# Token transposes of the last three passes moved from TensorE to DMA in a fused SSM and gated-FFN kernel

### Which function is being tuned?

```python
# L0_attn: B, L, D = 4, 4096, 2048; 32 complex states
Bu = einsum('bld,nd->bln', u, B_bar)
xs = associative_scan(a1*a2, a2*b1 + b2)        # along the tokens
y  = 2*real(einsum('bln,dn->bld', xs, C_tilde)) + D*u
# L0_ffn: HID = 5632, weights (wq - 128) * scale
h  = silu(qlinear(x, wq_gate)) * qlinear(x, wq_up)
f  = qlinear(h, wq_down)
x = x + layernorm(L0_attn(layernorm(x)))
x = x + layernorm(L0_ffn(layernorm(x)))
```

### Which lines change?

From the third pass on (`QD = 2`), the transposes of both kinds are no longer TensorE instructions with a ScalarE copy behind them, but DMA transposes from SBUF to SBUF that SyncE's queue issues between its loads and stores; all that waited for the copies waits for the DMA's semaphore. The slot of the input product, and with it the back half of the layer, is one later in these passes, and the offset of slots to steps in them is 3 in place of 4. The first pieces of the down weights are issued up to a step later. Gate weights are loaded as soon as the gate product that read their buffer is done (`g_mm`), where both halves waited for the up product (`u_mm`).

```diff
-FRONT = {4: (0, 1, 2, 3, 5, 6, 9, 10), 2: (0, 1, 2, 3)}
-BUS = {4: (5, 7, 10, 14), 2: (5, 7)}
-BACK = {4: (11, 15, 19, 23), 2: (11, 15)}
-OFF = (0, 4, 4, 4)
+FRONT = ((0, 1, 2, 3), (0, 1, 2, 3, 5, 6, 9, 10),
+         (0, 1, 2, 3, 5, 6, 9, 10), (0, 1, 2, 3, 5, 6, 9, 10), (0, 1, 2, 3))
+BUS = ((5, 7), (5, 7, 10, 14), (6, 8, 11, 15), (6, 8, 11, 15), (6, 8))
+BACK = ((11, 15), (11, 15, 19, 23), (12, 16, 20, 24), (12, 16, 20, 24),
+        (12, 16))
+QD = 2
+OFF = (0, 3, 3, 3)
-WD0_ISSUE = ((33, 35, 37, 40), (36, 38, 40, 42), (36, 38, 40, 42),
-             (29, 32, 35, 38), ())
+WD0_ISSUE = ((33, 35, 37, 40), (37, 39, 40, 42), (37, 39, 40, 42),
+             (30, 33, 36, 39), ())
...
+        def transpose_a(q, j):
+            fi = fi0(q) + j
+            blk = fi // 2
+            q_.wait_ge(a_app, fi + 1)
+            if blk >= 2:
+                q_.wait_ge(bu_mm, blk - 1)
+            if q >= 2 and j < 4:
+                q_.wait_ge(res_ok, OT[q - 2] + NO[q - 2])
+            q_.dma_start_transpose(
+                t1T[blk % 2].rearrange("p (k t) -> p k t", k=16)[
+                    :, :, (fi % 2) * 128:(fi % 2) * 128 + 128],
+                t1buf[fi % 2][:, :]).then_inc(t1t_in[fi % 4], 16)
+
+        def transpose_x(q, k):
+            q_.wait_ge(xn_ok, OT[q] + k + 1)
+            if k == 0 and q >= 2:
+                q_.wait_ge(res_ok, OT[q - 2] + NO[q - 2])
+            q_.dma_start_transpose(
+                xnt[q % 2][:, 0:16 * PASS[q]].rearrange(
+                    "p (k t) -> p k t", k=16)[
+                    :, :, k * 128:k * 128 + 128],
+                xnbuf[:, :]).then_inc(xnt_in, 16)
...
-            if p + 1 < NP:
+            if p + 1 < QD:
                 for j in range(4, 2 * NO[p + 1]):
                     u_tile(p + 1, j)
                 for k in range(NO[p + 1]):
                     x1_store(p + 1, k)
+            elif p + 1 < NP:
+                transpose_a(p + 1, 0)
+                transpose_a(p + 1, 1)
+                for j in range(2, 2 * NO[p + 1]):
+                    if 4 <= j + 2 < 2 * NO[p + 1]:
+                        u_tile(p + 1, j + 2)
+                    transpose_a(p + 1, j)
+                for k in range(NO[p + 1]):
+                    x1_store(p + 1, k)
+                    transpose_x(p + 1, k)
...
                 if hb + RING[p] < HB:
+                    g.wait_ge(g_mm, p * HB + hb + 1)
+                    gate_weights(p, hb + RING[p])
                     g.wait_ge(u_mm, p * HB + hb + 1)
-                    weights(p, hb + RING[p])
+                    up_weights(p, hb + RING[p])
...
             if fi >= 2:
-                s_.wait_ge(tp_mm, 2 * tj["a", fi - 2] + 2)
+                if fi - 2 < fi0(QD):
+                    s_.wait_ge(tp_mm, 2 * tj["a", fi - 2] + 2)
+                else:
+                    s_.wait_ge(t1t_in[(fi - 2) % 4], t1t_count(fi - 2))
...
-            t.wait_ge(tp_ev, 2 * tj["a", 2 * blk + 1] + 2)
+            if q < QD:
+                t.wait_ge(tp_ev, 2 * tj["a", 2 * blk + 1] + 2)
+            else:
+                for fi in (2 * blk, 2 * blk + 1):
+                    t.wait_ge(t1t_in[fi % 4], t1t_count(fi))
...
-            t.wait_ge(tp_ev, 2 * jobs_through(p))
+            if p < QD:
+                t.wait_ge(tp_ev, 2 * jobs_through(p))
+            else:
+                t.wait_ge(xnt_in, xnt_count(OT[p] + NO[p] - 1))
```

More of the change, by code:

```diff
@@ L32 @@
 RING = tuple(4 if n == 256 else 2 for n in PASS)
-FRONT = {4: (0, 1, 2, 3, 5, 6, 9, 10), 2: (0, 1, 2, 3)}
-BUS = {4: (5, 7, 10, 14), 2: (5, 7)}
-BACK = {4: (11, 15, 19, 23), 2: (11, 15)}
-LASTSLOT = {4: 32, 2: 24}
-OFF = (0, 4, 4, 4)
-WD0_ISSUE = ((33, 35, 37, 40), (36, 38, 40, 42), (36, 38, 40, 42),
-             (29, 32, 35, 38), ())
-WD0_CONV = ((38, 40, 42, 44), (39, 41, 43, 44), (39, 41, 43, 44),
-            (33, 36, 39, 42), ())
+FRONT = ((0, 1, 2, 3), (0, 1, 2, 3, 5, 6, 9, 10),
[3 more added lines that the diff above has]
+        (12, 16))
+LASTSLOT = (24, 32, 34, 34, 26)
+QD = 2
+OFF = (0, 3, 3, 3)
+WD0_ISSUE = ((33, 35, 37, 40), (37, 39, 40, 42), (37, 39, 40, 42),
+             (30, 33, 36, 39), ())
+WD0_CONV = ((38, 40, 42, 44), (40, 42, 44, 44), (40, 42, 44, 44),
+            (34, 37, 40, 43), ())
 DGS = ((0, 1, 2, 3),) * 4 + ((3, 0, 1, 2),)
@@ L214, in build_program @@
     wd_in = [sem(f"wd_in{i}") for i in range(4)]
+    t1t_in = [sem(f"t1t_in{i}") for i in range(4)]
+    xnt_in = sem("xnt_in")
     konst, signs, skip_ok = sem("konst"), sem("signs"), sem("skip_ok")
@@ L269, in build_program, with t1t_count, xnt_count @@
     tj = {}
-    for q in range(NP):
-        for s in range(LASTSLOT[NO[q]] + 1):
+    for q in range(QD):
+        for s in range(LASTSLOT[q] + 1):
             for j in range(2 * NO[q]):
-                if s == FRONT[NO[q]][j] + 3:
+                if s == FRONT[q][j] + 3:
                     tj["a", fi0(q) + j] = len(tj)
             for k in range(NO[q]):
-                if s == BACK[NO[q]][k] + 8:
+                if s == BACK[q][k] + 8:
                     tj["x", OT[q] + k] = len(tj)
+    def t1t_count(fi):
+        return 16 * sum(1 for f in range(fi0(QD), fi + 1)
+                        if f % 4 == fi % 4)
+    def xnt_count(go):
+        return 16 * (go + 1 - OT[QD])
     wuse = {}
@@ L425, in emit_gpsimd, with gate_weights @@
         g.dma_start(drep[:, :], d_in["drep"]).then_inc(d_rep_in, 16)
-        def weights(p, hb):
+        def gate_weights(p, hb):
             b, n = wuse[p, hb]
@@ L430, in weights, with up_weights @@
                 wg_in[b], 16)
+        def up_weights(p, hb):
+            b, n = wuse[p, hb]
             g.dma_start(wub[b][:, :], d_in["wu"][hb, :, :]).then_inc(
                 wu_in[b], 16)
+        def weights(p, hb):
+            gate_weights(p, hb)
+            up_weights(p, hb)
         def skip_term(go):
@@ L473, in emit_gpsimd @@
                     for k in range(NO[p + 1]):
-                        at = (FRONT[NO[p + 1]][front_of(k)] + 3 if k < 2
-                              else BACK[NO[p + 1]][k - 2] + 5)
+                        at = (FRONT[p + 1][front_of(k)] + 3 if k < 2
+                              else BACK[p + 1][k - 2] + 5)
                         if s == at:
@@ L481, in emit_gpsimd @@
                     if r == 0:
-                        g.wait_ge(tp_mm, 2 * jobs_through(p + 1))
+                        if p + 1 < QD:
+                            g.wait_ge(tp_mm, 2 * jobs_through(p + 1))
+                        else:
+                            for j in range(4):
+                                fi = fi0(p + 1) + 2 * NO[p + 1] - 4 + j
+                                g.wait_ge(t1t_in[fi % 4], t1t_count(fi))
+                            g.wait_ge(xnt_in, xnt_count(
+                                OT[p + 1] + NO[p + 1] - 1))
                         g.wait_ge(xn_ok, OT[p + 1] + NO[p + 1])
@@ L550, in evac_a @@
                 s_.wait_ge(bu_mm, blk - 1)
-            if q >= 2 and j < 4:
-                s_.wait_ge(res_ok, OT[q - 2] + NO[q - 2])
             for h in range(2):
@@ L563, in evac_x @@
             n = tj["x", OT[q] + k]
-            if k == 0 and q >= 2:
-                s_.wait_ge(res_ok, OT[q - 2] + NO[q - 2])
             for h in range(2):
@@ L575, in step @@
         def step(q, s, late):
-            no, fr, bk = NO[q], FRONT[NO[q]], BACK[NO[q]]
+            no, fr, bk = NO[q], FRONT[q], BACK[q]
             if not late:
@@ L601, in step @@
                         s_.wait_ge(x_nm, go + 1)
-                        if go >= 1:
+                        if 1 <= go <= OT[QD]:
                             s_.wait_ge(tp_mm, 2 * tj["x", go - 1] + 2)
+                        elif go > OT[QD]:
+                            s_.wait_ge(xnt_in, xnt_count(go - 1))
                         s_.activation(xnbuf[:, :],
@@ L607, in step @@
                                       bias=nm_x[go % 2]).then_inc(xn_ok, 1)
-            else:
+            elif q < QD:
                 for j in range(2 * no):
@@ L627, in l4_apply @@
                           bias=bi4[:, ti:ti + 1]).then_inc(l4_app, 1)
-        for s in range(LASTSLOT[NO[0]]):
+        for s in range(LASTSLOT[0]):
             step(0, s, False)
@@ L728, in insert @@
         def insert(q, s, half):
-            no, fr, bk, bu = NO[q], FRONT[NO[q]], BACK[NO[q]], BUS[NO[q]]
+            no, fr, bk, bu = NO[q], FRONT[q], BACK[q], BUS[q]
             if s == 3 and half == 0:
@@ L735, in insert @@
                         carry(q, b)
-                for j in range(2 * no):
+                for j in range(2 * no if q < QD else 0):
                     if s == fr[j] + 3:
@@ L741, in insert @@
                 for k in range(no):
-                    if s == bk[k] + 8:
+                    if s == bk[k] + 8 and q < QD:
                         transposes(q, tj["x", OT[q] + k], xnbuf, xn_ok,
@@ L806, in emit_tensor @@
                             t.wait_ge(carry_ok, blk0(p + 1) + NO[p + 1])
```

(3 more changed lines are left out.)

### Where does the old version spend its time?

How to read it: one execution, slowest core, us unless ns; L and a number is a source line. 1 busy time by engine, 2 the same in 40 slices (tenths; PEclk the granted TensorE clock), 3 DMA queues, 4 the chain that set the end, 5 groups by cost and what they waited for, 6 DMA issues and landing times.

```text
span 2083.0 us, 28664 instructions; the slowest of 8 cores (2068.0 to 2083.0 us)
## 1 busy us (share of the span) xinstructions
PE 1960.9 (94%) x11056; PEld 1059.9 (51%) x11056; DVE 717.3 (34%) x1121; ACT 530.6 (25%) x582; POOL 355.6 (17%) x546
## 2 busy tenths in 40 slices
PE   2589999999999999999999999999999999979996
PEld 2378864455444444445444444445444444558852
DVE  5656424343531232253441222252321122221124
ACT  4386400364331000165342000052231000021101
POOL 2033220131311100012221200012112200013300
PEclk9699999999999999999999999999999999989998
DMA  7577996654465543474445634274456443299854
GB/s 242 171 285 262 348 347 235 248 197 142 172 222 190 209 146 132 162 283 162 167 177 201 253 148 158 111 263 140 161 203 223 173 178 139 88 338 323 306 212 174
DMA packets 87251, 431.83 MB, mean 207 GB/s; under 512 B 10064, under 2 KB 10064, under 8 KB 66512
## 3 DMA queue, kind: packets, MB, share of 16 engines
q0 software_dynamic: 74448, 340.82, 46.0%
q1 hardware_dynamic: 12672, 89.18, 11.5%
HBM read 226.80 MB, written 33.55 MB: 125 GB/s over the span
## 4 chain that ended last, share of the span: by engine, by line
PE 85%; DMA 6%; DVE 3%; issue 2%; ACT 2%; DVEq 0%; SPq 0%; ACTq 0%; POOL 0%; POOLq 0%
PE ps L815 29%; PE ps L775 26%; PE ps L787 26%; DMA arena<-wg 3%; PE ps L679 2%; DMA out<-arena 2%; PE ps L695 2%; DVE arena L960 1%; DMA arena<-by 1%; DMA arena<-x1sp 1%; DMA arena<-wu 1%; PE ps L723 1%; PE ps L725 1%; DVE arena L1072 0%; ACT L641 0%
## 5 line engine op out<-in xcount | busy, mean ns | idle before, releaser
L775 PE MATMUL ps<-arena 128*128 128x512 bf16 (+1 forms) x3520 | 656.2, 340 | 33.1 <-DVE arena L1123 16.0
L787 PE MATMUL ps<-arena 128*128 128x512 bf16 (+1 forms) x3520 | 648.3, 338 | 0.9 <-ACT arena L641 0.5
L815 PE MATMUL ps<-arena 128*128 128x512 bf16 x2816 | 608.6, 379 | 0.0
L775 PEld LDWEIGHTS ps<-arena 128*128 128x128 bf16 x3520 | 347.1, 99 | 309.0 <-issue 45.8
L787 PEld LDWEIGHTS ps<-arena 128*128 128x128 bf16 x3520 | 344.4, 98 | 262.3 <-issue 1.4
L641 ACT ACTIVATE arena<-ps,arena 128x512 bf16<-128x512 f32 (+1 forms) x220 | 132.2, 602 | 1235.7 <-PE ps L775 1234.9
L815 PEld LDWEIGHTS ps<-arena 128*128 128x128 bf16 x2816 | 275.5, 98 | 331.9
L1123 DVE SCALAR_TENSOR_TENSOR arena<-ps,arena 128x512 bf16<-128x512 f32 (+1 forms) x220 | 141.4, 643 | 769.8 <-PE ps L787 740.7
L429 POOL DMA_DIRECT2D arena<-wg x220 | 122.2, 556 | 1249.3 <-PE ps L787 1187.3
L1132 DVE TENSOR_SCALAR arena<-arena 128x5632 bf16<-128x5632 bf16 x76 | 123.8, 1629 | 318.8 <-DMA arena<-wd 318.7
L431 POOL DMA_DIRECT2D arena<-wu x220 | 127.2, 578 | 2.4 <-issue 2.4
(11 more groups left out here) (112 smaller groups left out, 617.1 us busy)
## 6 DMA issues: line engine op xcount, KB each, us to landing
arena<-wg POOLq DMA_DIRECT2D x220, 512.0 KB, 3.9
arena<-wu POOLq DMA_DIRECT2D x220, 512.0 KB, 4.7
arena<-wd POOLq DMA_DIRECT2D x76, 1408.0 KB, 6.4
arena<-uprev SPq DMA_DIRECT2D x16, 1024.0 KB, 7.3
arena<-u SPq DMA_DIRECT2D x16, 1024.0 KB, 10.7
x1sp<-arena SPq DMA_DIRECT2D x16, 1024.0 KB, 4.3
arena<-x1sp SPq DMA_DIRECT2D x16, 1024.0 KB, 8.5
out<-arena SPq DMA_DIRECT2D x16, 1024.0 KB, 6.5
```

The source lines that it names most:

```text
L775: mm = t.matmul(ffn_bank(p, 2 * hb)[:, 0:n_tok], wgb[b][:, kt * 128:(kt + 1) * 128], xnt[p % 2][:, kt * n_tok:(kt + 1) * n_tok], start=(kt ...
L787: mm = t.matmul(ffn_bank(p, 2 * hb + 1)[:, 0:n_tok], wub[b][:, kt * 128:(kt + 1) * 128], xnt[p % 2][:, kt * n_tok:(kt + 1) * n_tok], start ...
L815: mm = t.matmul(s2_bank_ap(p, dg, ti), Hbuf[:, hb * n_tok + ti * 128: hb * n_tok + (ti + 1) * 128], wdp[r][:, o * 512:(o + 1) * 512], star ...
```

### How long did it take before?

| what | value |
|---|---|
| time, median of 3 (lowest to highest) | 2094.2 us (2087.42 to 2094.77) |
| profiled execution: time / span of the slowest core | 2084.53 us / 2083.0 us |
| spans of the eight cores | 2068.0 to 2083.0 us |
| mean granted TensorE clock of the cores | 0.979 to 0.983 |
| PE busy | 1960.9 us (94%) |
| DVE / ACT / POOL busy | 717.3 / 530.6 / 355.6 us |
| chain that ended last | PE 85%, DMA 6%, DVE 3%, issue 2%, ACT 2% |

### What was predicted before the run?

The prediction took the matrix engine to bound the kernel where the change acts, 98 to 99% busy in stretches with hidden products. Its sum was 2094.2 - 26.7 - 6 + 6 = about 2067 us, range 2048 to 2115.

### Did it help?

Change in run time: -1.3%.

| | kernel before | changed kernel |
|---|---|---|
| time, median (lowest to highest) | 2093.33 us of 4 (2087.42 to 2094.77) | 2066.98 us of 4 (2063.86 to 2178.41) |
| ratio | | 0.9869, 95% interval 0.9846 to 0.9892 |
| profiled execution: time / span of the slowest core | 2084.53 / 2083.0 us | 2067.93 / 2066.4 us |
| PE / ACT busy | 1960.9 / 530.6 us | 1920.6 / 475.4 us |
| mean granted TensorE clock of the cores | 0.979 to 0.983 | 0.976 to 0.980 |

The change made the kernel 1.3% faster, by 26.4 us. The trace of the changed kernel lacks the records of 156 matmuls; in a second trace of the same kernel, where none is missing, PE was busy for 1933.1 us, which is 27.8 us less than before.

What follows compares the result with a forecast made beforehand.

Steps and rivals of the forecast that it cites:

- Term 1: Hidden stretches: 30 of 48 transpose jobs leave the matrix engine's queue at 0.89 us each, saving 26.7 us.
- Term 2: Gate weights issued one product earlier gain 3.46 us; of the gate product's 15.7 us of waits, 6 us counted as saved.
- Term 3: Third tile's normalization waits for first tile's late-issued transpose, ScalarE holds back a SiLU; 6 us charged, including weights landing later.
- this should fit: DMA engines, only 51 to 58% busy, should take 30 transposes of 0.5 MB at 1.4 us each.
- The way to slower: Transposes hold DMA about 10 us each; matrix engine waits 105 us in all, ending near 2170 us; chance of slower 0.25.

### Why the time came out as forecast, and why the sum behind it did not

**The time.** 2067 us was forecast and 2066.98 us measured, but that is luck: two of the three terms were wrong by much, and their errors cancelled. The main cause of the gain is the gate part, by which a step's gate weights are loaded as soon as the gate product that read their buffer is done. With it alone in the kernel before, the ratio was 0.9917, 17.4 us. The whole change gave 0.9869 and, measured again, 0.9902, so the transposes on DMA add 3 to 10 us to it, and the lower figure isn't told from nothing. Without its gate part the change made the kernel slower, 1.0043: beside the DMA transposes the gate part is worth some 30 to 36 us.

**Term 1, 26.7 us for 30 transpose jobs that leave TensorE, "all on the path": right in size, but mostly given back.** Where nothing waits for the DMA it is there in full: with plain copies in place of the transposes (values left untransposed), and the first pair of a pass issued ahead of the last result store, the three hidden stages that make the next inputs took 12.3, 12.0 and 6.1 us less than with the gate part alone, 30.4 us in sum. With the real transposes the same stages differ from the gate part alone by -12.5, +2.9 and +6.6 us: 3 us are left of it. The new slots and their offset, which are part of both differences, were not run by themselves; the 3.7 us by which 30.4 exceeds 26.7 may be theirs. (Stages here are medians of the eight cores, from the first gate product of a pass to its first down product.)

**Term 2, 6 us for gate weights: too small.** The gate part alone shortened the stages by 11.7 us on the median core. The waits of the gate product for its weights fell by 8.4 us (mean of the cores, 14.2 to 5.8 us), because weights that land in 3.9 us now have one product more, 3.46 us. The prediction had counted only a part of these waits, and so the term was too small. The 3 us between 8.4 and 11.7 are not settled. That 11.7 us is less than the 17.4 us of the ratio lies at least in part in the traces, which hold one execution each: that of the kernel before took 2084.53 us, less than any that this ratio was made of (2085.59 to 2101.34 us), and over the executions of the ratio the mean span of the eight cores fell by 17.4 us as well.

**Term 3, 6 us for a late SiLU: the mechanism was right, the size was off by more than four times.** The step that failed is the price of a transpose: at the rate at which SyncE's queue moved its other data, 372 GB/s, it was put at 1.4 us, and "this should fit" followed. That rate was that of packets of 8 KB, and it is right for a plain copy of the same bytes (1.35 us). The trace after has 2048 packets of 256 bytes for a transpose, with a recorded time of 3.9 us of all 16 DMA engines in the mean, 2.6 us for the ten transposes of normalized results and 4.5 us for the twenty of input tiles, which fall in fuller stretches. The latter landed 10.6 us after their issue in the median (21.0 at most). At the start of the third and fourth of the hidden stages they met the last output tiles' stores and loads and the weights. The normalization of the third tile waited for the first transpose in ScalarE's queue, SiLU behind it, and the up product 8.3 and 14.9 us behind that; the clock granted to TensorE then fell as well, to 0.77 in the 24 us around the longer wait.

```profile
1368.00:1392.00 24.00, 9.08 (x42) 0.77 1.30 196
```

This window of the changed kernel (us, PE busy, clock, DMA share, GB/s) shows TensorE busy for 9.08 of 24 us, and the DMA engines full with 196 GB/s through them. (A share over 1 means packets that overlap on an engine.) With plain copies issued at the same place the like window moved 324 GB/s:

```profile
1362.00:1386.00 24.00, 20.46 (x90) 0.93 0.87 324
```

The other half of "this should fit", that the engines are only 51 to 58% busy, was a mean over 240 and 300 us. The trace of the kernel before has the stretch itself, where the last output tiles meet the next input tiles, and there the engines were already full:

```profile
890.00:902.00 12.00, 10.02 (x48) 1.00 1.03 332
902.00:914.00 12.00, 12.00 (x69) 1.00 1.00 388
```

With copies and the early pair the same two stages were shorter by 14.9 and 12.7 us, so the term is 28 us, where 6 had been charged.

**Late or slow?** Both are needed. With the first pair issued ahead of the last result store, the real transposes of input tiles took 12.5 us to land in the median and up to 27.6 on the slowest core, and the kernel gained nothing (0.9925). As plain copies that land in 4.3 us in the median but are issued late, they left 5 to 10 us of waits (0.9821). Both edits together took the waits away (0.9759).

**The way to slower** that the prediction named, transposes in small pieces that hold the DMA engines some 10 us each, was half true: the pieces are small, at 3.9 us each they hold the engines for well under half of that, and the earlier gate weights cover most of it. Without these the gate product waited 27.2 us for weights in the mean of the cores, where it had waited 14.2 us before, and the kernel was slower (1.0043).

### What carries over to other kernels?

Price a DMA by the packets that it will be cut into, not by the rate of another transfer on its queue, and look at what else the engines carry in the stretch where it falls: a mean DMA share of 0.58 over 300 us hid one of 24 us that was full. When a job goes from a busy engine to a DMA, follow the buffer that it reads: here that buffer's next writer stands in a queue ahead of work that the busy engine needs. And take the parts of a change apart even where the sum comes out right; here a small reordering of weight loads was worth most of the gain.

### What did the runs show of the hardware?

A DMA transpose of 0.52 MB within SBUF took 3.9 us of all 16 engines by its packets' recorded time in the mean of 30 (2048 of 256 bytes, 30 ns each), 136 GB/s, and a plain copy of the same bytes 1.35 us (128 of 4 KB, 169 ns each), 388 GB/s. Where the queues were quieter, the transposes of the normalized results took 2.6 us (21 ns a packet, 200 GB/s) and the copies in their place 1.29 us; the former landed in 4.3 to 6.7 us (median 5.6), the latter in 2.9 to 5.4 (median 3.2).

The Trainium skill, "Advanced Engine Details and Errata", section "X-Bar Transpose (TRN2)", says that transposes are as fast as regular DMAs, with 350 to 400 GB/s expected; "DMA: Bandwidth & Descriptors", section "Latency and other measured facts", gives 261 GB/s where the middle dimension isn't contiguous. By the latter figure a transpose here would take 2.0 us, an estimate from that page. This case's traces don't agree with the first: a transpose cost 2.9 times a copy in the mean, and 2.0 times where the queues were quieter. The second is nearer, but 2.6 us were measured there, and 3.9 us in the mean.

The issue itself held SyncE's queue: 5.1 us for one transpose of an input tile in the median and 12.3 at most in the changed kernel, against 0.47 us in the median for a plain copy.

```profile
L346 SPq DMA_TRANSPOSE arena<-arena x20: 1317/5100/12272, 401.2 to 1397.8; - x20
...
DMA to landing us min/median/max: 5.0/10.6/21.0
```

The first line has the least, median and longest issue in ns, the second the time to landing, of the 20 input-tile transposes on the slowest core. A load or store that stands behind them in that queue is issued only when they are: in the third hidden stage two transposes held the queue from 885.62 to 897.57 us, and the next load was issued at 897.66.
